# A scan kernel on one core: the next block's first sweep moved ahead of the flag's load, and a sweep's scores kept once and masked by VectorE

## What was changed

The scores of a sweep are written once, as 33 columns. The exponential covers 32 columns and goes to a tile `Enar`; VectorE then spreads it over the four sequences and multiplies it with a mask of 0 and 1 into `Ein`. The constant part shrinks from 229 to 97 columns, and the product that put the mask into it is gone. The first sweep of the next block, with its reciprocal, scaling, exponential and mask product, is issued in front of the load of the flag and writes to buffers of its own; if the flag asks for more sweeps, it is made again behind them. The window scores of the block after (`prep_window`) also move ahead of the flag, while the maximum over them (`prep_max`) stays behind it. The block's own constant part is copied by VectorE alone, behind the flag.

```diff
             def weigh_a(k, weights, rows_, start=False, stop=True):
-                a_sum = mm(ps_na[k % 2][:, 0:AB].rearrange("p (b i) -> p b i", b=B), weights, every(rows_[:, W:GX + 1]),
-                           start=start, stop=stop)
+                a_sum = mm(ps_na[k % 2][:, 0:G1], weights, rows_[:, W:GX + 1], start=start, stop=stop)
...
-                mm(a, zexp[W:AUG, :], every_zero, stop=False)
-                mm(a[:, :, 0:S], ident, const("mask_in").rearrange("p (b i) -> p b i", b=B), start=False, stop=False)
...
+            def first_sweep(slot, c):
+
+                pe.wait_ge(r1_ready, c)
+                pe.wait_ge(e1_ready, c)
+                mm(ps_na0[:, 0:G1], Eold[1][:], R[slot][:, W:GX + 1], start=False).then_inc(first_a, 1)
+                mm(ps_nb0[:, 0:GX + 1], Eold[1][:], R[slot][:, 0:GX + 1], start=False).then_inc(first_b, 1)
...
             def sweeps(n, p, prep):
...
-                if prep:
-                    prep_window(n, 1 - p)
-                pe.wait_ge(r1_ready, c)
-                pe.wait_ge(e1_ready, c)
-                weigh_a(0, Eold[1][:], R[slot])
-                weigh_b(0, Eold[1][:], R[slot])
                 const_a(1, Apart)
                 const_b(1, Apart)
...
             def next_start(n, p, prep, c):
 
                 if prep:
                     pe.wait_ge(apart_ready, n)
                     first_const()
+                    old1_scores(n, 1 - p, c + 1)
                 flag_sum(c)
-                if prep:
-                    old1_scores(n, 1 - p, c + 1)
-                else:
-                    hold(pe, "pe", ct_ready, c + 1)
+                if scanned(n + 2):
+                    prep_window(n + 1, p)
...
                 values(n - 1, 1 - p, 1)
+                if prep:
+                    first_sweep(p, c + 1)
                 pe.reg_mov(left, PAIRS)
                 load_flag(c)
...
             def weights(k):
-                act.activation(Ein[k % 2][:].rearrange("p (b i) -> p b i", b=B),
-                               ps_na[k % 2][:, 0:AB].rearrange("p (b i) -> p b i", b=B)[:, :, 0:S], ACT.Exp, scale=rz
-                               ).then_inc(e_done, 1)
+                act.activation(Enar[:], ps_na[k % 2][:, 0:S], ACT.Exp, scale=rz).then_inc(n_done, 1)
...
+            def mask_weights(dst):
+                return v.tensor_tensor(dst[:].rearrange("p (b i) -> p b i", b=B),
+                                       Enar[:].unsqueeze(1).to_broadcast([P, B, S]),
+                                       inside[:].rearrange("p (b i) -> p b i", b=B), ALU.mult)
+
+            def weights(k, t):
+                v.wait_ge(n_done, t)
+                mask_weights(Ein[k % 2]).then_inc(e_done, 1)
...
+            def first_rows(c):
+                v.wait_ge(first_a, c)
+                v.reciprocal(rz_first, ps_na0[:, S:S + 1]).then_inc(first_recip, 1)
+                v.wait_ge(first_recip, c)
+                v.wait_ge(first_b, c)
+                v.tensor_scalar(Xfirst[:, 0:GX], ps_nb0[:, 0:GX], rz_first, None, ALU.mult).then_inc(x_first, 1)
+                v.wait_ge(n_first, c)
+                mask_weights(Efirst).then_inc(e_first, 1)
...
             def scan_block(n, p):
...
+                v.tensor_copy(Asb[:], ps_nb0[:, 0:GX + 1]).then_inc(b_kept, 1)
                 if prep:
-                    prep_max(n)
-                for k in range(FIXED):
+                    prep_max(n, checks(v, n, extra) + 1)
+                for k in range(1, FIXED):
...
                 compare(c, p)
+                if prep:
+                    old1_rows(p, c + 1)
                 flag_out(c)
                 if prep:
-                    old1_rows(p, c + 1)
+                    first_rows(c + 1)
                 v.reg_mov(left, PAIRS)
                 load_flag(c)
```

More of the change, by code:

```diff
@@ L28 @@
 G1 = S + 1
-AG, AB = 0, B * G1
-ALEN = AB + GX + 1
 FIXED = 6
 FULL = FIXED - 1
+LATER = FIXED - 1
+LATER_E = FULL - 1
 AUG = W + B
@@ L88, in build @@
         ps_flag = ps_na1[0:1, 200:201]
-        ps_const = ps_a[:, 0:ALEN]
+        ps_const = ps_a[:, 0:GX + 1]
         ps_old = ps_a[:, 256:256 + P]
@@ L147, in build @@
         zexp = sb("zexp", [AUG, P])
-        Apart = sb("Apart", [P, ALEN])
-        Asb = sb("Asb", [P, ALEN])
+        Apart = sb("Apart", [P, GX + 1])
+        Asb = sb("Asb", [P, GX + 1])
+        Enar = sb("Enar", [P, S])
         Eold = [sb(f"Eold{i}", [P, P]) for i in range(2)]
@@ L152, in build @@
         Ein = [sb(f"Ein{i}", [P, P]) for i in range(2)]
+        inside = hot[2]
+        Efirst, Xfirst = hot[0], hot[1][:, 0:GX + 1]
         Dn = sb("Dn", [P, S])
@@ L158, in build @@
         col = sb("col", [P, 8])
-        mx, mxb, rz, dmax, dgt = (col[:, i:i + 1] for i in range(5))
+        mx, mxb, rz, dmax, dgt, rz_first = (col[:, i:i + 1] for i in range(6))
         flag = sb("flag", [1, 1], I32)
@@ L206, in build @@
         pre_pe, pre_dve = sem("pre_pe"), sem("pre_dve")
-        ld_aug = sem("ld_aug")
+        ld_aug, mask_made = sem("ld_aug"), sem("mask_made")
         sblk_ready, win_scored, win_max, win_maxb, shift_ready, step_ready = (
@@ L215, in build @@
                              "old1n_psum", "e1_ready", "r1_ready"))
-        a_psum, b_psum, recip_done, x_done, x_again, e_done, a_kept, b_kept = (
-            sem(s) for s in ("a_psum", "b_psum", "recip_done", "x_done", "x_again", "e_done", "a_kept", "b_kept"))
+        a_psum, b_psum, recip_done, x_done, x_again, n_done, e_done, b_kept = (
+            sem(s) for s in ("a_psum", "b_psum", "recip_done", "x_done", "x_again", "n_done", "e_done", "b_kept"))
+        first_a, first_b, first_recip, x_first, n_first, e_first = (
+            sem(s) for s in ("first_a", "first_b", "first_recip", "x_first", "n_first", "e_first"))
         dif_ready, dmax_got, dmax_ready, flag_psum, flag_ready = (
@@ L587, in _ @@
             pe.reg_mov(extra, 0)
-            def every(a):
-                return a.unsqueeze(1).to_broadcast([P, B, G1])
             def weigh_a(k, weights, rows_, start=False, stop=True):
-                a_sum = mm(ps_na[k % 2][:, 0:AB].rearrange("p (b i) -> p b i", b=B), weights, every(rows_[:, W:GX + 1]),
-                           start=start, stop=stop)
+                a_sum = mm(ps_na[k % 2][:, 0:G1], weights, rows_[:, W:GX + 1], start=start, stop=stop)
                 if stop:
@@ L606, in const_a @@
             def const_a(k, part):
-                mm(ps_na[k % 2][:, 0:AB], ident, part[:, AG:AG + AB], stop=False)
+                mm(ps_na[k % 2][:, 0:G1], ident, part[:, W:GX + 1], stop=False)
             def const_b(k, part):
-                mm(ps_nb[k % 2][:, 0:GX + 1], ident, part[:, AB:ALEN], stop=False)
+                mm(ps_nb[k % 2][:, 0:GX + 1], ident, part[:], stop=False)
             def prep_window(nb, q):
@@ L636, in prep_old0, with prep_const @@
                 key_scores(AUG_STEP, q, slot, ps_old, ps_old0n, old0_all, old0_psum)
-            def prep_zero(nb):
+            def prep_const(nb, slot):
                 pe.wait_ge(zrow_ready, nb)
+                pe.wait_ge(r0_ready, nb)
                 pe.wait_ge(e0_ready, nb)
                 hold(pe, "pe", zexp_ready, nb)
-                a = ps_a[:, AG:AG + AB].rearrange("p (b i) -> p b i", b=B)
-                every_zero = zrow[W:AUG, W:GX + 1].unsqueeze(1).to_broadcast([B, B, G1])
-                mm(a, zexp[W:AUG, :], every_zero, stop=False)
-                mm(a[:, :, 0:S], ident, const("mask_in").rearrange("p (b i) -> p b i", b=B), start=False, stop=False)
[L647 to L654, removed]
+                mm(ps_const, zexp[W:AUG, :], zrow[W:AUG, :], stop=False)
+                mm(ps_const, Eold[0][:], R[slot][:], start=False).then_inc(const_psum, 1)
             def load_flag(c):
@@ L680, in sweeps @@
                 c = checks(pe, n, extra)
-                t0 = pe.snap(extra) + (n - 2) * FIXED
-                te = pe.snap(extra) + (n - 2) * FULL
+                t0 = pe.snap(extra) + (n - 2) * LATER
+                te = pe.snap(extra) + (n - 2) * LATER_E
                 slot = 1 - p
-                if prep:
-                    prep_window(n, 1 - p)
-                pe.wait_ge(r1_ready, c)
-                pe.wait_ge(e1_ready, c)
-                weigh_a(0, Eold[1][:], R[slot])
-                weigh_b(0, Eold[1][:], R[slot])
                 const_a(1, Apart)
@@ L694, in sweeps @@
                 for k in range(1, FIXED):
[L695 to L699, removed]
                     if k == 1:
-                        pe.wait_ge(a_kept, nb)
+                        pe.wait_ge(x_first, c)
+                        pe.wait_ge(e_first, c)
+                        weigh_a(1, Efirst[:], Xfirst)
+                        weigh_b(1, Efirst[:], Xfirst)
                         pe.wait_ge(b_kept, nb)
+                    else:
+                        pe.wait_ge(x_done, t0 + k)
+                        pe.wait_ge(e_done, te + k)
+                        if k < FULL:
```

(101 more changed lines are left out.)

## The program it belongs to

```python
B, T, D = feature.shape                 # 4, 2048, 256
W = 64
q_local = feature @ wq_w + wq_b
init_buf = feature[:, :W, :]

def step(buf, q_i):
    ki = jnp.concatenate([buf, jnp.zeros((B, 1, D), feature.dtype)], axis=1)
    scores = jnp.einsum('bwd,d->bw', q_i[:, None, :] * ki, w2_w) + w2_b[0]
    alpha = jax.nn.softmax(scores, axis=1)
    v_i = jnp.einsum('bwd,bw->bd', ki, alpha)
    return jnp.concatenate([buf[:, 1:, :], v_i[:, None, :]], axis=1), v_i

_, vs = jax.lax.scan(step, init_buf, jnp.transpose(q_local[:, W:, :], (1, 0, 2)))
y = jnp.tanh(v_local) * feature + feature
return _layer_norm(y, ln_g, ln_b)
```

## The kernel as it stood

| what | before |
|---|---|
| median time | 2156.61 us |
| the profiled execution: its time, its span | 2162.24 us, 2160.4 us |
| TensorE busy (share of span) | 1724.0 us (80%) |
| VectorE busy | 1060.5 us (49%) |
| ScalarE busy | 637.6 us (30%) |
| GpSimd busy | 728.1 us (34%) |
| mean granted clock of TensorE | 0.872 |
| from 500 to 850 us, inside the scan: TensorE, VectorE, ScalarE, GpSimd busy | 316.38, 158.04, 104.18, 135.07 us |
| granted clock in that stretch | 0.87 |
| from one flag to the next in the chain of waits | 511.00 to 525.66 us |

### Its profile

One profiled execution on the slowest core, in us unless ns is written; L12 is line 12 of the kernel. 1 busy time (PEld: TensorE's weight loads), 2 busy tenths in 40 slices (PEclk: granted clock), 3 DMA queues, 4 the chain that ended last, 5 costly groups with the idle time before them and its releaser, 6 DMA issues.

```text
span 2160.4 us, 39750 instructions
## 1 busy us (share of the span) xinstructions
PE 1724.0 (80%) x11923; PEld 1446.8 (67%) x11923; DVE 1060.5 (49%) x3154; ACT 637.6 (30%) x1565; POOL 728.1 (34%) x1170
## 2 busy tenths in 40 slices
PE   5688889899898989899567999999999999991000
PEld 4576777777777777777345788788878788881000
DVE  2144444444444444444496554555454555444665
ACT  2422223222223222323201334344334443440000
POOL 1122334333333333333304231313131322106876
PEclk9888888888888888989688999999999999995555
DMA  5500000000000000000000121212122121105444
GB/s 129 145 13 10 0 10 10 10 10 10 10 10 10 10 10 10 10 0 10 20 0 29 41 82 54 79 40 82 47 79 77 51 79 50 49 20 174 127 127 125
DMA packets 81656, 100.40 MB, mean 46 GB/s; under 512 B 16985, under 2 KB 71074, under 8 KB 81442
## 3 DMA queue, kind: packets, MB, share of 16 engines
q1 hardware_dynamic: 69282, 65.75, 9.8%
q0 software_dynamic: 12288, 33.57, 5.4%
HBM read 65.74 MB, written 33.56 MB: 46 GB/s over the span
## 4 chain that ended last, share of the span: by engine, by line
PE 73%; issue 11%; POOL 7%; DVE 5%; ACT 2%; DMA 1%; ACTq 0%; POOLq 0%; SPq 0%; DVEq 0%
PE bank L505 71%; POOL wbuf L483 5%; DVE h_low L1374 1%; ACT h_high L1050 1%; PE bank L574 1%; PE bank L676 1%; DVE w_low L1362 1%; PE bank L847 1%; ACT arena L909 1%; POOL rstd_out L496 0%; DVE dT_high L1352 0%; DVE dT_low L1355 0%; DMA bqcol<-in_L_attn_wq_b 0%; DVE dT L1285 0%; POOL w_both L451 0%
## 5 line engine op out<-in xcount | busy, mean ns | idle before, releaser
L505 PE MATMUL bank<-w_both,h_high 128*128 128x512 f32 x1024 | 370.2, 403 | 28.9 <-DVE h_low L1374 16.8
L1055 ACT ACTIVATE arena<-bank,b1T 128x512 f32<-128x512 f32 x256 | 176.5, 689 | 547.3 <-PE bank L505 547.1
L1374 DVE TENSOR_TENSOR h_low<-arena,h_high 128x512 fp32r<-128x512 f32 x256 | 202.9, 805 | 231.3 <-ACT h_high L1050 231.2
L458 POOL DMA_INDIRECT stage<-x_rows,slot_token x128 | 138.0, 1078 | 517.0 <-PE bank L847 387.4
L505 PE MATMUL bank<-w_both,h_low 128*128 128x256 f32 x1024 | 289.4, 283 | 0.0
L961 ACT ACTIVATE Ein<-bank,col 128x128 f32<-128x128 f32 x322 | 118.2, 367 | 486.3 <-DVE col L1135 473.8
L505 PEld LDWEIGHTS bank<-w_both,h_high 128*128 128x128 f32 x1024 | 194.8, 190 | 79.0 <-DVE h_low L1374 22.1
L505 PE MATMUL bank<-X,Ein 128*128 128x132 f32 (+1 forms) x1140 | 222.0, 318 | 2.2 <-DVE X L1139 2.0
L505 PE MATMUL bank<-dT_high,w_high 128*128 128x512 f32 x512 | 200.4, 391 | 5.4 <-POOL w_both L451 3.5
L505 PE MATMUL bank<-dT_high,w_low 128*128 128x512 f32 x512 | 200.5, 392 | 0.0
L505 PE MATMUL bank<-dT_low,w_high 128*128 128x512 f32 x512 | 200.0, 391 | 0.0
(11 more groups left out here) (174 smaller groups left out, 2818.1 us busy)
## 6 DMA issues: line engine op xcount, KB each, us to landing
wbuf<-in_L_ffn_w SPq DMA_DIRECT2D x16, 1024.0 KB, 8.0
expert_out<-orow SPq DMA_DIRECT2D x32, 512.0 KB, 2.9
stage<-in_L_attn_feature SPq DMA_DIRECT2D x64, 128.0 KB, 2.5
x_rows<-xs SPq DMA_DIRECT2D x16, 512.0 KB
out<-stage SPq DMA_DIRECT2D x64, 128.0 KB, 2.6
xs<-x_rows SPq DMA_DIRECT2D x8, 512.0 KB, 9.4
stage<-x_rows,slot_token POOLq DMA_INDIRECT x128, 2.9
wbuf<-expert_out,slot_get POOLq DMA_INDIRECT x128, 2.9
```

The costliest lines, as they stand in the source:

```text
L458: pool.indirect_dma_start(stage[j % 2][:, t, :], None, x1d, bass.IndirectOffsetOnAxis(ap=slot_token[:, n:n + 1], axis=0), bounds_check=NT ...
L505: return pe.matmul(o, l, r, start=start, stop=stop, **kw)
L1055: act.activation(h_raw[:, m, :], ps_h[m % len(ps_h)][:], ACT.Relu, bias=b1T[:, bass.ds(e, 1), m:m + 1].rearrange("p o m -> p (o m)")).then ...
L1374: v.tensor_tensor(h_low[:, m, :], h_raw[:, m, :], h_high[:, m, :].bitcast(F32), ALU.subtract).then_inc(h_ready, 1)
```

## Timing with the edit

The edit cost 10.8% of the run time.

The kernel became slower: 2388.14 us (median of 4 runs, 2386.32 to 2390.16) against 2156.19 us before, a ratio of 1.1076 with a 95% interval of 1.1057 to 1.1095. That is 232 us more.

The account below looks back on a forecast made before the run. TensorE was taken to set the scan's pace (316.38 of 350 us busy). Per block 0.6 + 1.4 - 0.7 - 0.4 = 0.9 us saved, 56 us over 62 blocks, giving 2101 us, range 2050 to 2150.

Parts of the forecast that it names:

- TensorE loses three quarters of the score columns: In the scan's sweeps, TensorE sheds those columns and the mask product (0.49 us); about 1.4 us less a block in all.
- 0.4 us for a lower clock: In each block of the scan, 0.4 us taken back because idle TensorE is followed by a stretch at 0.50 (1.2 GHz).
- The rival, 2185 us with a clock held at 0.50 by gaps: In most of each block, longer-chain gaps in TensorE hold clock 0.50; sweeps about 2.2 us, total about 2185 us; chance slower 0.13.
- The first sweep ahead of the flag, 0.6 us a block: At the flag, first sweep and window scores move ahead, its reciprocal, scaling and exponential run under the load; saves 0.6 us.
- VectorE's mask product, 0.3 us: In each sweep, VectorE's product follows the scaling and takes 0.3 us, so a sweep lasts at least some 1.45 us.
- The wait for the shift, 0.7 us: In sweep 1, TensorE waits for the maximum-to-shift chain, which starts some 1.5 us later; 0.7 us a block taken back.

## Review

### Why the prediction was wrong

It forecast 2101 us (2050 to 2150) by a sum of 0.9 us saved in each of 62 blocks; the kernel took 2388.14 us, 232 us more than before.

**The main cause.** The narrowing of the scores' products from 132 to 33 columns kept TensorE's clock at 0.50 (1.2 GHz) through the whole scan, where the kernel before had 0.87. With only those products made 132 columns wide again, their extra columns read by nobody and all else of the change kept, the clock was 0.87 and the time 2107.7 us: 280 us came back. With 66 columns the clock was 0.50 and the time 2387.2 us. With the first sweep put back behind the flag and the products left narrow the clock was 0.50 too, and the time 2415.0 us. That the width decides is shown by these runs; by what rule of the clock it does so, none of them shows.

- **"TensorE loses three quarters of the score columns", with about 1.4 us a block expected in the sweeps.** This step failed, and twice. First, the columns were no time. A sweep has two products for the scores and two for the rows (97 columns), each with its load of 128 columns of weights. At clock 0.50 such a group of four stood 0.86 us before the next with 33 score columns, 0.86 with 66 and 0.87 with 132. At the full clock, in the trace of the kernel before, the four took 0.45 us with 132 columns, and four products of 8 columns each took 0.44. The Trainium skill, page "TensorE: Matmul & The Clock Gate", section "LDWEIGHTS (loading the stationary operand)", says that a weight load takes its time by the columns of the weights. The trace agrees in so far as the distance of the products, 0.11 us each at the full clock, did not follow the streamed columns. Second, the saving was booked without asking what it does to the clock. The other half of the step, the mask put in by TensorE, was a real saving, though less than the 0.49 us that its row shows: it overlaps the next products, which begin 0.32 us after it (520.27 to 520.59). With the clock back, the distance from sweep 3 to sweep 4 fell from 2.08 to 1.48 us.
- **"0.4 us for a lower clock", read from the stretch at 0.50 that follows the idle flag.** This step failed: by the run with 132 columns the term is 4.5 us a block (280 us in 62 blocks). I had taken the low clock for an effect of idle time alone. In the changed kernel TensorE was busy 98% of the scan and stayed at 0.50; with 132 columns it was busy 86% and had 0.87. The same page of the Trainium skill, section 'Part 1: The HAM clock gate (the "warmup" mystery)', says that the throttled state is the default and that activity releases it. The trace agrees in so far as the wider products got the clock released, 0.87 against 0.50. By the profile's busy time it does not: the busier kernel, at 98%, was the throttled one.
- **The rival, 2185 us with a clock held at 0.50 by gaps.** It named the right symptom with a chance of 0.13 and the wrong reason, and its size was off by 200 us. It let each sweep take 2.2 us, a distance read in a block that was only partly at 0.50; the sweeps took 2.76, 2.70, 1.86 and 3.44 us, since all that stands between them (shift, keys, logits, constant part) also runs at half the clock.
- **The first sweep ahead of the flag, 0.6 us a block.** Moved alone, with the window scores, it brought 63 us, but not by the path that was forecast. The gain is the clock's, 1.00 against 0.87 from 500 to 850 us. In blocks wholly at 1.00 the move cost time: they took 12.9 to 13.5 us from one shift to the next (54 blocks), against 12.4 to 12.8 us in the kernel before (7 blocks). At the flag TensorE was still idle for 0.3 to 0.8 us. At clock 0.50, where TensorE is late in any case, the move was worth 0.43 us a block (2415.0 us without it, 2388.1 with it).
- **VectorE's mask product, 0.3 us.** It took 0.28 us, and a sweep of 1.48 us agrees with the least length that was forecast, 1.45 us.
- **The wait for the shift, 0.7 us.** The wait was forecast rightly and sized too low where the clock is full. With 132 columns TensorE waited 25.1 us in 25 waits for GpSimd's last step of the shift, with the first sweep moved alone 27.4 us in 26 waits, 1.0 us each. In the changed kernel, where TensorE is late itself, it was only 6.2 us in 20 waits, 0.3 us each.

That 2107.7 us, the time with the wide products, lies near the forecast 2101 is luck. It was reached without the narrow products that the forecast counted on, and at the full clock a block of that kernel is 0.27 us longer than one of the kernel before (12.67 against 12.40 us), not 1.3 us shorter as 0.6 + 1.4 - 0.7 had it. Its mean clock is that of the kernel before, 0.87, and its gain of 48 us lies in the blocks that run partly at 0.50: 14.66 us at a mean clock of 0.77, where the kernel before took 15.39 us at 0.84.

### What to carry to other kernels

Before products are made narrower, see what sets their distance: where each one loads 128 columns of weights, streaming fewer columns may save nothing, as here with 8, 33, 66 and 132 columns. Then read the granted clock of that stretch: this kernel went in and out of 0.50 before, stayed at 0.50 once its products streamed less, and then four products with their loads took 0.86 us in place of 0.45. When two kernels differ in clock, compare a part of them at the same clock before a difference in time is put down to a dependence: the moved first sweep made the kernel 63 us faster and its full-clock blocks longer. And time two changes apart; here one brought 63 us and the other hid it under 295.

### What the runs showed of the hardware

- TensorE busy for 97.6% of 350 us was granted 0.50 without a break, and with wider products at a busy share of 85.5% it was granted 0.87; with the first sweep moved alone and a busy share of 84.5% it was granted 1.00. The Trainium skill, page "Perfetto Trace Analysis", section "Identifying the Most-Contended Engine", warns that the matmul busy share is no measure of how near TensorE is to its best. The trace agrees: the slowest kernels here, at 2388 and 2415 us, have the highest busy shares (98% and 95%).
- The effect was all or nothing in this kernel: 33 and 66 columns gave 2388.1 and 2387.2 us, 132 columns 2107.7 us. Widths between 66 and 132 were not run.
- At the full clock four fp32 products, each with a load of 128 columns of weights, took 0.45 us with 132 and 97 columns and 0.44 us with 8; at 0.50 they took 0.86 to 0.87 us with 33 to 132 score columns.
- TensorE's load of the flag cost 1.29 us of idle time with the first sweep behind it, 0.68 us in another block. With the first sweep queued ahead of it and the clock at 0.50, the gap between that sweep's products and the next was no longer seen; at the full clock 0.3 to 0.8 us of it stayed.
